# Edge sort with prefix tables of four chunks side by side, and loads placed behind the node work of the first layer

### What is the reference?

```python
h = relu(layernorm(x));  x = x + L0(h, edge_index)     # 2 message steps, gathers h[src], h[dst]
h = relu(layernorm(x));  x = x + L1(h, edge_index)
h = relu(layernorm(x));  x = x + L2(h, edge_rel=edge_type_16)   # uses rel_scale[edge_rel]
h = relu(layernorm(x));  x = x + L3(h, edges=edge_attr_64, distances=edge_weight1)
# the record of an edge:
#   src, dst % 128,
#   edges @ We + be                         (8)
#   relu(distances @ Wd1 + bd1) @ Wd2 + bd2 (8)
#   rel_scale[edge_rel]                     (8)
```

### What was edited?

Two things are changed together.

In the sort, the running table stands four times side by side, one copy for each chunk of a step. Six or seven small bf16 matmuls raise copy r by the chunks in front of it, so ScalarE copies all four tables at once, one lookup result of four tables is picked by one multiply and one reduce, and the row number is made in four operations of four columns. The terms are made of fewer, wider products: two chunks of attributes to a transpose, four chunks of distances and types to one product, the bias as rows of the weight matrix. ScalarE instead of VectorE copies the terms into the record. Record buffers are four steps deep. The rows of distances and types are loaded for two steps at a time, in four pieces each.

Outside the sort, the nodes, a few weights and the keys are loaded first, the transposes of the nodes, the first layer norm, the global vector and the first row table of layer 0 are computed, and only then the keys are counted and sorted. The blank fill of the record table, all other weights, the zeroes of the sums and the term weights are issued while VectorE and TensorE count.

```diff
@@ sort_edges, VectorE
-                    for g in range(n):
-                        dve.wait_ge(looked, at + (g + 1))
-                        last = nc.vector.scalar_tensor_tensor(junk[:, j, g, P:P + NB], k["iota"][:, 0:NB], hi_col[:, ds(at + g, 1)], ps[:, 2 + (j * G + g) % 4, 0:NB],
-                                                              ALU.is_equal, ALU.mult, accum_out=base[:, j, g:g + 1])
-                        last.then_inc(chain, 1)
...
+                    dve.wait_ge(looked, i * 4 + (j + 1))
+                    nc.vector.tensor_tensor(found[:, b, 0:n, 0:NB], ps[:, 2 + b, 0:n * NB].rearrange("p (g t) -> p g t", g=n), hot_hi[:, b, 0:n, :], ALU.mult).then_inc(chosen, 1)
+                    dve.wait_ge(chosen, i * 4 + (j + 3))
+                    nc.vector.tensor_reduce(slot[:, b, 0:n], found[:, b, 0:n, :], AX.X, ALU.add).then_inc(summed, 1)
+                    dve.wait_ge(summed, i * 4 + (j + 1))
+                    nc.vector.tensor_scalar(place[:, b, 0:n], slot[:, b, 0:n].bitcast(i32), P - 1, None, ALU.bitwise_and).then_inc(split, 1)
+                    nc.vector.tensor_scalar(share[:, b, 0:n], slot[:, b, 0:n], WHOLE, 1.0 / P, ALU.subtract, ALU.mult).then_inc(split, 1)
...
@@ sort_edges, TensorE
-                    for g in range(n):
-                        pe.wait_ge(copied, at + (g + 1))
-                        nc.tensor.matmul(ps[:, 0, 0:NB], hot_lo[:, j, g, :], hot_hi[:, j, g, :],
-                                         start=False, stop=True, skip_group_check=True).then_inc(counted, 1)
...
+                    for g in range(n - 1):
+                        done = count(b, g, g + 1, n - 1)
+                    done.then_inc(counted, 1)
+                    if after is not None:
+                        terms.turn(pe, *after)
+                    terms.multiply(pe, i, j, kept, n == G)
+                    pe.wait_ge(copied, i * 4 + (j + 1))
...
+                    for g in range(n):
+                        done = nc.tensor.matmul(ps[:, 2 + b, g * NB:(g + 1) * NB], hot_lo_t[:, b, g, :], run[:, b, g, :],
+                                                start=True, stop=True, skip_group_check=True)
+                    done.then_inc(looked, 1)
+                    if n == G:
+                        for g in range(n):
+                            done = count(b, g, 0, g)
+                        done.then_inc(added, 1)
@@ sort_edges, ScalarE
-                    for g in range(n):
-                        act.wait_ge(counted, at + (g + 2))
-                        nc.scalar.activation(run[:, j, g, :], ps[:, 0, 0:NB], ACT.Copy).then_inc(copied, 1)
-                    if before:
+                    act.wait_ge(counted, i * 4 + (j + 1))
+                    nc.scalar.activation(run[:, b, 0:n, :].rearrange("p g t -> p (g t)"), ps[:, 0, 0:n * NB], ACT.Copy).then_inc(copied, 1)
+                    if after is not None:
+                        terms.fill(act, *after)
+                    if again:
                         for g in range(n):
                             act.wait_ge(sent[j][g], i * 16)
...
+                    act.wait_ge(terms.done, i * 4 + (j + 3))
+                    nc.scalar.activation(out[:, j, 0:n, 2:W_REC], ps[:, 4 + b, 0:n * 3 * H].rearrange("p (g w) -> p g w", g=n), ACT.Copy).then_inc(kept, 1)
@@ EdgeTerms
-        self.nc.vector.tensor_tensor(self.out[:, j, 0:n, 2:W_REC], self.ps[:, 1, 0:n * 3 * H].rearrange("p (g w) -> p g w", g=n),
...
+        self.nc.tensor.matmul(self.ps[:, 4 + b, 0:self.G * TERM], self.stack[:, b, :], self.w_rest[:, :], start=True, stop=False, skip_group_check=True)
+        for pair in range(2 if whole else 1):
+            last = self.nc.tensor.matmul(self.ps[:, 4 + b, pair * 2 * TERM:(pair + 1) * 2 * TERM], self.attr_t[:, b, pair * P:(pair + 1) * P],
+                                         self.w_attr[:, :], start=False, stop=True, skip_group_check=True)
@@ sort_edges, the block that counts (new there)
+            @block.sync
+            def _(sp):
+                loads.rest(sp, k)
+                terms.load_weights(sp)
+                loads.landed(sp)
@@ Loads (new)
+    def rest(self, sp, k):
...
+        for n in range(7):
+            sp.dma_start(self.rec.rearrange("(p v) w -> p v w", p=P)[:, n * PART:(n + 1) * PART, :], self.blank[:, :, :]).then_inc(self.filled, 16)
+        for dst, src in self.jobs:
+            sp.dma_start(dst, src).then_inc(self.weights_in, 16)
+        for table in self.sums:
+            sp.dma_start(table.rearrange("(p t) f -> p t f", p=P), k["zeros"][:, None, :].to_broadcast([P, NB + 1, F])).then_inc(self.sums_cleared, 16)
@@ build
-            fill_records(nc, rec)
-            load_keys(nc, k, a["src"], a["dst"], keys[:, :, 0], key_col, keys[:, :, 1], *key_rows, ps)
-            sort_edges(nc, k, key_col, keys[:, :, 1], keys, rec, g["block"], ps, key_rows, "d", a, (g["count"], g["begin"]))
-        sorted_index(nc, k, rec, g, ps)
...
-        w = load_weights(nc, top, a, k, sums)
...
-        load_nodes(nc, k, a["x"], xt, ps)
...
+                loads.begin(nc)
+                rows = s.sb("first_rows", [P, NB, 2 * F])
+                layer0_start(nc, k, w, table2, rows, xt, ht, glob, ps, loads)
...
+                load_keys(nc, k, loads, keys[:, :, 0], key_col, keys[:, :, 1], *key_rows, ps)
+                sort_edges(nc, k, key_col, keys[:, :, 1], keys, rec, g["block"], ps, key_rows, "d", a, (g["count"], g["begin"]), loads)
+            sorted_index(nc, k, rec, g, ps)
+            layer0(nc, k, w, g, table2, xt, ht, glob, ps)
```

More of the change, by code:

```diff
@@ L223, in __init__ @@
         self.bd1 = c.sb("bd1", [P, 1])
[L224 to L228, removed]
+        self.zeroed, self.weights, self.typed = c.sem("zeroed"), c.sem("term_weights"), c.sem("type_ids")
+        self.attr_in = [c.sem(f"attr_in{j}") for j in range(2)]
@@ L229, in __init__ @@
+        self.dist_in = [c.sem(f"dist_in{j}") for j in range(3)]
+        self.type_in = [c.sem(f"type_in{j}") for j in range(3)]
         self.hots, self.hidden = c.sem("type_hots"), c.sem("dist_hidden")
         self.turned, self.moved = c.sem("attr_turned"), c.sem("attr_moved")
-        self.done, self.kept = c.sem("terms_done"), c.sem("terms_kept")
-        self.admitted, self.let = c.sem("loads_admitted"), c.sem("turns_admitted")
-    def load_weights(self, sp):
[L236 to L244, removed]
@@ new lines, in __init__, with clear_weights @@
+        self.done = c.sem("terms_done")
+    def clear_weights(self, pool):
+        nc = self.nc
+        nc.gpsimd.memset(self.w_attr[:, :], 0.0).then_inc(self.zeroed, 1)
+        nc.gpsimd.memset(self.w_rest[:, :], 0.0).then_inc(self.zeroed, 1)
+        nc.gpsimd.memset(self.raw[:, :, :, :], 0.0).then_inc(self.zeroed, 1)
+        nc.gpsimd.memset(self.drow[:, :, :], 0.0).then_inc(self.zeroed, 1)
+        nc.gpsimd.memset(self.trow[:, :, :], 0).then_inc(self.zeroed, 1)
+    def load_weights(self, sp):
+        a, G, TERM = self.a, self.G, self.TERM
+        sp.wait_ge(self.zeroed, 5)
+        jobs = [(self.w_attr[0:ATTR, 0:H], a["L3_gnn_We"]), (self.w_attr[ATTR:2 * ATTR, TERM:TERM + H], a["L3_gnn_We"])]
+        for g in range(G):
+            dist = slice(self.HID0 + g * HID_D, self.HID0 + (g + 1) * HID_D)
+            kind = slice(self.TYPE0 + g * TYPES, self.TYPE0 + (g + 1) * TYPES)
+            at = g * TERM
+            jobs += [(self.w_rest[dist, at + H:at + 2 * H], a["L3_gnn_Wd2"]),
+                     (self.wd1[dist, :], a["L3_gnn_Wd1"].rearrange("o p -> p o")),
+                     (self.bd1[dist, :], a["L3_gnn_bd1"].rearrange("(p o) -> p o", o=1)),
+                     (self.w_rest[kind, at:at + H], a["L3_gnn_be"].rearrange("(o h) -> o h", o=1).to_broadcast([TYPES, H])),
+                     (self.w_rest[kind, at + H:at + 2 * H], a["L3_gnn_bd2"].rearrange("(o h) -> o h", o=1).to_broadcast([TYPES, H])),
+                     (self.w_rest[kind, at + 2 * H:at + 3 * H], a["L2_gnn_rel_scale"])]
+        for to, source in jobs:
+            sp.dma_start(to, source).then_inc(self.weights, 16)
+        sp.wait_ge(self.weights, 16 * len(jobs))
@@ new lines, in load_rows @@
+    def load_rows(self, sp, i, h, whole=True):
+        G = self.G
+        at = (i * (4 * G) + 2 * h * G) * P
+        for row, arrived, first, used in ((self.drow, self.dist_in[h], self.HID0, self.hidden), (self.trow, self.type_in[h], self.TYPE0, self.hots)):
+            sp.wait_ge(used, i * 4 + (2 * h))
+            source = self.a["edge_weight1"].rearrange("e o -> (e o)") if row is self.drow else self.a["edge_type_16"]
+            for g in range(G):
+                sp.dma_start(row[first + g * HID_D:first + (g + 1) * HID_D, 2 * h:2 * h + 2, :],
+                             source[ds(at, 2 * G * P)].rearrange("(s g p) -> g s p", g=G, p=P)[g:g + 1].to_broadcast([HID_D, 2, P])).then_inc(arrived, 16)
@@ new lines, in load_last_rows @@
+    def load_last_rows(self, sp, i):
+        G = self.G
+        at = i * (4 * G) * P
```

(231 more changed lines are left out.)

336 lines of the change are left out of this document (115 added, 221 removed).

### What does the profiler show before the change?

How to read it: one execution, slowest core, us unless ns; L and a number is a source line. 1 busy time by engine, 2 the same in 40 slices (tenths; PEclk the granted TensorE clock), 3 DMA queues, 4 the chain that set the end, 5 groups by cost and what they waited for, 6 DMA issues and landing times. The chain is left out here.

```text
span 7917.2 us, 146985 instructions
## 1 busy us (share of the span) xinstructions
PE 5592.1 (71%) x31871; PEld 4510.9 (57%) x31872; DVE 5137.2 (65%) x18685; ACT 1400.5 (18%) x3612; POOL 5041.5 (64%) x4817
## 2 busy tenths in 40 slices
PE   2677777388888788887699899768888874555533
PEld 1666666266666566666455555447888753333322
DVE  7788888277777577777555555447777753555564
ACT  0333333022222121111122222100001110000000
POOL 0666666177777377777188888617777724777751
PEclk6555555699999899999799999977767775555556
DMA  1444444444444344445155555514545524333420
GB/s 64 110 110 111 110 109 106 148 131 131 131 130 130 74 130 132 132 130 128 28 83 80 80 80 83 88 39 128 131 129 130 132 39 76 85 85 86 85 58 26
DMA packets 929162, 791.02 MB, mean 100 GB/s; under 512 B 580951, under 2 KB 748308, under 8 KB 927668
## 3 DMA queue, kind: packets, MB, share of 16 engines
q0 software_dynamic: 264032, 434.24, 23.8%
q1 hardware_dynamic: 649788, 342.32, 17.7%
q10 hardware_dynamic: 15264, 13.50, 0.8%
HBM read 700.00 MB, written 88.28 MB: 100 GB/s over the span
## 5 line engine op out<-in xcount | busy, mean ns | idle before, releaser
L1005 POOL DMA_INDIRECT there<-table_wide,idx x1664 | 1584.6, 952 | 781.1 <-issue 550.0
L1588 POOL DMA_INDIRECT partial_sums<-row_sums1a,idx1a x632 | 1000.9, 1584 | 230.6 <-issue 184.8
L1912 POOL DMA_INDIRECT there<-table_wide,idx x832 | 828.8, 996 | 447.9 <-issue 248.6
L2353 POOL DMA_INDIRECT there<-table_narrow,idx x832 | 792.1, 952 | 485.0 <-issue 252.6
L649 POOL DMA_INDIRECT rec<-out_recd,posd x806 | 805.2, 999 | 396.6 <-issue 212.9
L1096 PE MATMUL ps<-here,hot_t 128*128 x3328 | 970.8, 416 | 82.7 <-DVE there L1047 62.5
L1104 PE MATMUL ps<-relu,hot_s 128*128 128x128 f32 x3328 | 759.0, 316 | 315.7 <-DVE hot_s L1036 312.3
L1521 PE MATMUL ps<-src_hot1a,edge_parts1a 128*128 128x512 bf16 x4800 | 868.4, 334 | 0.0
L2435 PE MATMUL ps<-here,hot_t 128*128 x1664 | 507.6, 463 | 494.6 <-DVE prod L2380 442.2
L1104 PEld LDWEIGHTS ps<-relu,hot_s 128*128 128x128 f32 x3328 | 560.6, 199 | 498.4 <-issue 470.9
L1047 DVE TENSOR_TENSOR there<-there,ps 128x512 f32<-128x512 f32 x832 | 567.5, 682 | 328.1 <-PE ps L1096 327.7
(11 more groups left out here) (413 smaller groups left out, 10338.9 us busy)
## 6 DMA issues: line engine op xcount, KB each, us to landing
locrows<-loc_row SPq DMA_DIRECT2D x416, 256.0 KB
krowd<-key_row SPq DMA_DIRECT2D x201, 256.0 KB
src_rows1a<-src_row SPq DMA_DIRECT2D x79, 512.0 KB
there<-table_wide,idx POOLq DMA_INDIRECT x2496, 2.8
lrowd<-lo_row SPq DMA_DIRECT2D x201, 128.0 KB
attr_raw<-in_edge_attr SPq DMA_DIRECT2D x201, 128.0 KB
there<-table_narrow,idx POOLq DMA_INDIRECT x832, 3.5
rec<-out_recd,posd POOLq DMA_INDIRECT x806
```

What stands on the lines that cost most here:

```text
L1005: nc.gpsimd.indirect_dma_start(there[:, j, q, :], None, table, bass.IndirectOffsetOnAxis(idx[:, j, q:q + 1], 0)).then_inc(gathered[j][q], 16)
L1588: nc.gpsimd.indirect_dma_start(sums[q % TABLES], bass.IndirectOffsetOnAxis(idx[:, j, q:q + 1], 0), out[:, j, q, :], None, compute_op=ALU.a ...
L1912: nc.gpsimd.indirect_dma_start(there[:, j, q, :], None, table, bass.IndirectOffsetOnAxis(idx[:, j, q:q + 1], 0)).then_inc(gathered[j][q], 16)
L2353: nc.gpsimd.indirect_dma_start(there[:, j, q, :], None, table, bass.IndirectOffsetOnAxis(idx[:, j, q:q + 1], 0)).then_inc(gathered[j][q], 16)
```

### How long did it take before?

| what | us |
|---|---|
| median of 3 runs (7930.02 to 7971.64) | 7939.46 |
| the profiled execution's own time | 7918.95 |
| its span | 7917.2 |
| GpSimd busy in the span | 5041.5 (64%) |
| TensorE matmul busy | 5592.1 (71%) |
| VectorE busy | 5137.2 (65%) |

### Did it help?

Change in run time: -2.8%.

The kernel after takes 7723.1 us (median of 4 runs, 7710.86 to 7738.7) against 7943.2 us before (4 runs): a ratio of 0.9719, 95% interval 0.9685 to 0.9754. It is faster by some 220 us; the two profiled executions are 205.7 us apart (7917.2 and 7711.5 us span).

The account below looks back on a forecast made before the run. GpSimd's indirect DMAs were taken to pace the sort, with a floor of 5.05 us per step. From 7939 us, 137 us in the sort and 80 us outside were subtracted, giving 7722 us, range 7660 to 7820.

Parts of the forecast that it names:

- of the sort 137 us were forecast: In the sort: 201.5 steps, each 0.68 us shorter, were to save about 137 us.
- GpSimd's indirect DMAs as the pace of the sort: In the sort: no engine is full; GpSimd's four indirect DMAs per step set the pace, 5.80 us per step.
- The floor of 5.05 us per step: In the sort: GpSimd's 276.6 us of work plus 72.1 us of issue in 69 steps, which the change leaves in place.
- The margin added on top (5.1 to 5.15 us): In the sort: the step time expected after the change, slightly above the floor of 5.05 us.
- The loop from landed DMAs over ScalarE's record copy: In the sort: landed DMAs release ScalarE's record copy, which holds up VectorE's terms copy; GpSimd waits 48.0 us for that.
- Makes the record buffers four deep, so the loop should no longer reach GpSimd: In the sort: four-deep buffers, with the terms copy on ScalarE behind the next step's fill, keep the loop from GpSimd.
- The 80 us outside the sort: Outside the sort: earlier start, hidden weight loads, shorter passage and smaller items give 89 us, of which 80 are kept.
- the deduction: Outside the sort: 89 us is cut to 80 because new fills and key loads share the queue.
- the start, forecast 31 us earlier: Kernel start: VectorE's start at 36.37 us, after 28.27 us waiting for the blank fill, comes some 31 us earlier.
- the 40 and 10 us forecast for it: Before layer 0: weight loads go behind the counting, 40 us; about 10 of 12.90 us before the first product go.
- The way to a slower kernel, SyncE with seven issues per step: In the sort: seven DMA issues, not five, and shorter pieces limit steps to 6.5 us; about 8000 us; slower 0.04.

### Why was the prediction right?

The pace of the sort (GpSimd's DMAs), the remedy (deeper record buffers) and the size of the gain were forecast rightly; the route inside the sort was only half right. That the time came out within 2 us (forecast 7722, measured 7723.1) is luck: of the sort 137 us were forecast and 123.7 came, of the rest 80 were forecast and 93.0 came, and these two misses of 13 us cancel.

**The main cause.** Over half of the gain comes from the sort: before, GpSimd, which writes the sorted records with 806 indirect DMAs, stood dry between steps, because a record buffer was one of two and the records sent from it landed 3.3 to 4.6 us after the last issue of their step; 276 scatters in 400 us became 307 when that wait was taken off its path. With the record buffers made four deep and nothing else changed but the loops that address them, the kernel before already does the whole of it: from first to last scatter 1047.6 us, as after the full change, against 1171.3 us. The rest comes from the passage from the sort to layer 0, 115.2 us shorter, less 22.2 us for the node work that now stands ahead of the sort. With the new order of loads alone the ratio is 0.9909 (0.9879 to 0.994).

**GpSimd's indirect DMAs as the pace of the sort: right.** After the change the idle time before a scatter is 93.6 us in 400, of which 85.4 are issue. Leaving out one scatter of four lowers the step from 5.20 to 4.76 us, so GpSimd was the limit; but the next limit lies only 0.44 us below it.

**The floor of 5.05 us per step: too low, 5.20 measured.** It took 276.6 us of work and 72.1 us of issue for 69 steps. But those 72.1 us were the issue of 223 scatters only; in front of the others the same 0.3 us stood inside waits that the profile books on VectorE or ScalarE. Some 0.3 us before each scatter and 1.0 us of work make 4 x 1.30 = 5.20 us. The margin added on top (5.1 to 5.15 us) took up about half of the slip of 0.15 us: 137 us were forecast for the sort, 123.7 came.

**The loop from landed DMAs over ScalarE's record copy: right in kind, wrong in route.** It was forecast that landed DMAs release ScalarE's record copy, "which holds up the terms". That step failed: in the 400 us read, VectorE's copy of the terms shows no wait for their products, and the 11.5 us in front of it are all issue. The wait for landed records reached GpSimd by VectorE's row numbers and its copy, which come after the landing, and by ScalarE's in-order stream: while it stood at the record copy, the next running tables were not copied, TensorE's counts waited for them, and VectorE for TensorE. By the booked waits the second branch is the wider one: VectorE itself stood waiting for landed records only 0.8 us in 400, for TensorE's counts 44.6 us. The waits of the kernel before, 700 to 1100 us (us in total, times, longest):

```profile
PE ps L597 <- ACT rund L622: 111.3, 67, 3.5
ACT rund L622 <- PE ps L597: 81.9, 202, 1.2
POOL rec L649 <- issue: 72.1, 223, 2.0
POOL rec L649 <- DVE out_recd L285: 48.0, 39, 1.7
DVE hot_lod L524 <- PE ps L597: 44.6, 52, 2.0
DVE out_recd L285 <- issue: 11.5, 34, 0.3
...
DVE based L545 <- DMA rec<-out_recd,posd: 0.8, 2, 0.4
```

**"Makes the record buffers four deep, so the loop should no longer reach GpSimd": enough, but not needed.** With two-deep records in the kernel after, the time is 7719.31 us and the scatter stretch 1050.6 us. The new sort with the old depth does the same as more buffers with the old sort; by its trace, because fewer operations stand between landing and the next scatter. A gain of one of them can't be added to that of the other.

The Trainium skill ("Perfetto Trace Analysis", section "Optimization Strategy") says that the same gap repeating on the engine that should be saturated can mean too few buffers. The trace agrees, with 48.0 us of such gaps in 400 and 123.7 us won in the sort by two more buffers; it also shows a second way to close them. The Trainium skill's page "DMA: Bandwidth & Descriptors", section "Anatomy of one DMA — SWDGE (gpsimd) path", gives some 2.0 us as the fixed cost of a DMA issued by GpSimd, most of it the receipt of the write. Here it took 3.3 to 4.6 us from the end of the issue until the waiting engine moved. By an estimate with the 2.0 us of that page of the Trainium skill, plus the 2.3 us from ScalarE's release to the next scatter in the turn read from the kernel before (899.85 to 902.17 us), a turn would take less than the some 5 us that GpSimd works on its other buffer, and the ring would have looked harmless.

**The 80 us outside the sort: right in kind, 93.0 measured.** The forecast was 89 us less 9 for shared queues. Passage and start add up to -115.2 + 22.2 = -93.0 us; the deduction was not needed where weights and fills ran while VectorE counted, for counting 13 chunks takes 2.21 us before and after. Row by row the terms look otherwise than in the sum, because the node work of layer 0, which the sum left out as merely moved, went from the passage to the start: the start, forecast 31 us earlier, puts the keys on VectorE at 64.44 us instead of 42.58, and the passage lost more than the 40 and 10 us forecast for it.

**The way to a slower kernel, SyncE with seven issues per step: a real limit, but too large in the forecast.** It was put at 6.5 us per step. With one scatter of four left out the step settles at 4.76 us, and at 4.48 us when the attributes' load is also issued ahead of the eight row loads; what sets the rest is not settled. Both lie under GpSimd's 5.20 us, so SyncE costs nothing in the kernel after.

### What carries over to other kernels?

An engine that issues stores from a ring of buffers runs dry when landing plus all work between landing and the next issue is longer than its own work on the other buffers; compare these two times first, then either deepen the ring or shorten that work, and don't count both. A floor taken from a profile must hold the issue time that hides inside booked waits: divide it by the instructions it belongs to. Loads that nothing needs yet belong beside a stretch that leaves the DMA queues idle, as the counting did before (DMA share 0.00 from 80 to 200 us): with them, and with the node work moved ahead of the sort, the passage became 115 us shorter and the start 22 us longer.

### What did the runs show of the hardware?

The landing of 128 scattered records of 104 bytes, seen by the engine that waits for it, took 3.3 to 4.6 us from the end of GpSimd's issue in the three turns read in the kernel before, several times its 1.0 us of work. GpSimd needs 1.0 us for such a DMA and 0.3 us in front of it, 1.30 us in all (400 us for 307). Eight small row loads hold SyncE's queue for 3.67 us (1.90 + 1.77), about 0.46 us each, where a whole one of the kernel before takes 0.33 to 0.39 us, so cutting one load into four pieces delays whatever is issued behind it. The granted TensorE clock stayed at 0.50 in the sort, the lower of its two levels (1.2 and 2.4 GHz); matmuls were busy 297.69 us of 400 there after the change and 281.15 before. What would have raised it was not tried.
